# Turning small attention outputs on VectorE, feature-major queries and keys, and an earlier weight quantisation, in an eight-core transformer block

## What was changed

Keys and queries of the first attention are projected feature-major. A 0/1 matrix `blk` sums the squares of a head's 16 features by matmul: for the keys the result is spread over features (`ksum_ps`), for the queries it lands row-major as 128x16 (`qsum_ps`). Keys are scaled by their inverse root where `kT2` is written; the queries' inverse root multiplies the scores after the maximum is subtracted, half 0 on GpSimd, half 1 on VectorE. The order of features within the small heads is another, so that the normalised output is turned by 32x32 block transposes on VectorE, straight into `oT`; `turn` and its PSUM bank go. The value bias enters by a one-row matmul, the output bias is added to `xT` by GpSimd ahead of time instead of by matmuls, `shift1` is copied out by ScalarE and biased by GpSimd, pieces of `ada` change places, and the second half of gate and up is quantised ahead of the last group of heads.

```diff
-        "w_qv1": (P, 2, KD, D)                    # one load
+        "w_qv1": (2, P, KD, D), "b_v2": (1, D)    # loads in_w_q1, in_w_v1, in_b_v2
@@ GpSimd
+                if made == "w1_apply_made":
+                    pool.wait_ge(sem("shifted1"), 1)
+                    pool.wait_ge(sem("qr_made"), 1)
+                    G.tensor_tensor(sc[:, 0:H // 2, :], sc[:, 0:H // 2, :], qr[:, 0:H // 2].unsqueeze(2).broadcast_to([P, H // 2, T]), ALU.mult
+                                    ).then_inc(sem("scaled1_0"), 1)
...
+                G.tensor_scalar(xT[:, k, :], xT[:, k, :], b_out[:, k:k + 1], None, ALU.add).then_inc(sem("x_biased"), 1)
...
+            G.tensor_tensor(shift1, shift1, ada_b[:, 0:D], ALU.add).then_inc(sem("mod_kept_shift1"), 1)
@@ TensorE, first attention
-                last = mm(k_ps, xn[:, k, :], w_qkv1[:, K1, k, :], start=(k == 0), stop=(k == KD - 1))
-            last.then_inc(sem("qk_made"), 1)
-            accumulate(q_ps, [(xn[:, k, :], w_qkv1[:, Q1, k, :]) for k in range(KD)]).then_inc(sem("qk_made"), 1)
+                for m in range(KD):
+                    last = mm(kT_ps[:, m, :], w_qkv1[:, K1, k, m * P:(m + 1) * P], xn[:, k, :], start=(k == 0), stop=(k == KD - 1))
...
+            keep_warm(1, 7)
+            for m in range(KD):
+                pe.wait_ge(sem("k_squared"), m + 1)
+                mm(ksum_ps[:, m, :], blk[:, :], ksq[:, m, :], start=True, stop=True).then_inc(sem("ksum_made"), 1)
+            loaded(pe, "in_w_q1")
+            for m in range(KD):
+                last = accumulate(qT_ps[:, m, :], [(w_qkv1[:, Q1, k, m * P:(m + 1) * P], xn[:, k, :]) for k in range(KD)])
...
+            def sum_queries():                    # between the two halves of the first scores
+                pe.wait_ge(sem("q_squared"), 1)
+                for m in range(KD):
+                    last = mm(qsum_ps[:, :, m, :], qsq[:, m, :], blk[:, 0:P:HD].rearrange("p (g r) -> p g r", r=2), start=True, stop=True)
...
-            keep_warm(3, 7)
-            for n, c in enumerate((1, 0)):
-                pe.wait_ge(sem("qkn_made"), n + 1)
-                for k in range(KD):
-                    last = tr(qkT_ps[c][:, k, :], qk[:, (c * KD + k) * P:(c * KD + k + 1) * P], ident[:, :])
-            keep_warm(1, 7)
@@ TensorE, after head_out
-            ada(0, 0, 1)
-            turn(1)
-            ada(0, 1, 2)
+            ada(0, 0, 2).then_inc(sem("shift1_made"), 1)
...
-            ada(0, 2, 3)
+            mm(v_ps[1], ones[0:1, :], b_v2[0:1, :], start=True, stop=False)
             scores(2)
...
-            ada(0, 3, 4).then_inc(sem("mod_made0"), 1)
+            ada(2, 0, 1)
             for c in range(2):
                 mm(y2_ps[c], xT[:, c, :], ident[:, :], start=True, stop=False)
-                mm(y2_ps[c], ones[0:1, :], b_out[0:1, COLS[c]], start=False, stop=False)
             head_out(2)
-            ada(2, 0, 1)
-            turn(2)
-            ada(2, 1, 2).then_inc(sem("mod_made_scale2"), 1)
+            ada(0, 2, 4).then_inc(sem("scale1_raw"), 1)
...
+            ada(2, 1, 2).then_inc(sem("mod_made_scale2"), 1)
             ada(1, 0, 4).then_inc(sem("mod_made1"), 1)
@@ ScalarE
-                f(sq[:, cols], src, ACT.Square)                       # row-major, 128x256, twice
-                inverse_root(hr[:, cols], hr[:, cols], HD, eps6, f"hr_made{n}")
+                f(ksq[:, m, :], kT_ps[:, m, :], ACT.Square).then_inc(sem("k_squared"), 1)
+            inverse_root(kr[:, :, :], ksum_ps, HD, eps6, "kr_made")   # 128x256
+            f(qT[:, :, :], qT_ps, ACT.Copy).then_inc(sem("qT_kept1"), 1)
+            f(qsq[:, :, :], qT[:, :, :], ACT.Square).then_inc(sem("q_squared"), 1)
+            inverse_root(qr[:, :], qsum_ps.rearrange("p g k r -> p (g k r)"), HD, eps6, "qr_made")   # 128x16
@@ VectorE
-                V.tensor_reduce(hr[:, hs], heads(sq[:, cols]), AX.X, ALU.add)
-                V.tensor_tensor(heads(qk[:, cols]), heads(src), hr[:, hs].unsqueeze(2).broadcast_to([P, H, HD]), ALU.mult)
-                V.tensor_scalar(kT2[:, :, :, e, :], by_seq(qkT_ps[1]), kscale[:, e:e + 1], None, ALU.mult)
+                V.scalar_tensor_tensor(kT2[:, :, :, e, :], kT_ps.rearrange("p k (b t) -> p k b t", t=T), kscale[:, e:e + 1],
+                                       by_seq(kr[:, :, :]), ALU.mult, ALU.mult).then_inc(sem("kT_kept1"), 1)
...
+                        V.tensor_tensor(sc[:, hs, :], sc[:, hs, :], qr[:, hs].unsqueeze(2).broadcast_to([P, H // 2, T]), ALU.mult
+                                        ).then_inc(sem("scaled1_1"), 1)
...
+                V.transpose(oT[:, :, :].rearrange("p k n -> p (k n)"), on[:, :]).then_inc(sem(f"oT_kept{l}"), 1)
-            V.tensor_copy(oT[:, :, :].rearrange("p r (b t) -> p b r t", t=T), oT_ps).then_inc(sem("oT_kept1"), 1)
...
+                if g == 3:
+                    for step in range(3):
+                        quantise(1, step)
                 keep_q(g)
...
-            for piece in (1, 2):
-                for step in range(3):
-                    quantise(piece, step)
+            for step in range(3):
+                quantise(2, step)
```

More of the change, by code:

```diff
@@ L42 @@
 PACK1 = {"xT": KD * N, "cond": KD * B, "b_emb": 2 * KD, "g_norm": KD, "gq": 1, "gk": 1, "even": 1, "odd": 1,
-         "b_qk2": 2 * KD, "b_v2": KD}
-ROWS = {"ada_b": 6 * D, "b_out": D, "out_b": D, "ffn_b2": D, "norm_w": D}
+         "b_qk2": 2 * KD, "b_out": KD}
+ROWS = {"ada_b": 6 * D, "out_b": D, "ffn_b2": D, "norm_w": D}
 PACK3 = {"qkv_b": 3 * H, "ffn_b1": KF}
@@ L62 @@
 SHAPES = {
-    "pack1": (P, N1), "pack3": (P, N3), "rows": (P, NR),
-    "w_emb": (2, P, KD, D), "w_k1": (P, KD, D), "w_qv1": (P, 2, KD, D), "w1_fold": (P, KD, D), "w1_apply": (P, KD, D), "w_k2": (P, KD, D), "w_qv2": (P, 2, KD, D), "w_out2": (P, KD, D),
+    "pack1": (P, N1), "pack3": (P, N3), "rows": (P, NR), "b_v2": (1, D),
+    "w_emb": (2, P, KD, D), "w_k1": (P, KD, D), "w_qv1": (2, P, KD, D), "w1_fold": (P, KD, D), "w1_apply": (P, KD, D), "w_k2": (P, KD, D), "w_qv2": (P, 2, KD, D), "w_out2": (P, KD, D),
     "ada_w": (NA, P, KD, ADA), "w_gate_up": (P, KD, 2 * F), "w_down": (P, KB, D),
@@ L83, in build @@
         pack1, pack3 = sb("pack1", [P, N1]), sb("pack3", [P, N3])
-        rows = sb("rows", [P, NR])
+        rows, b_v2 = sb("rows", [P, NR]), sb("b_v2", [1, D])
         def part(tile, at, name, k=None):
@@ L91, in build @@
         b_emb, g_norm, gq, gk = (part(pack1, AT1, n) for n in ("b_emb", "g_norm", "gq", "gk"))
-        even, odd, b_qk2, b_v2 = (part(pack1, AT1, n) for n in ("even", "odd", "b_qk2", "b_v2"))
-        ada_b, b_out, out_b, ffn_b2, norm_w = (part(rows, ATR, n) for n in ("ada_b", "b_out", "out_b", "ffn_b2", "norm_w"))
+        even, odd, b_qk2, b_out = (part(pack1, AT1, n) for n in ("even", "odd", "b_qk2", "b_out"))
+        ada_b, out_b, ffn_b2, norm_w = (part(rows, ATR, n) for n in ("ada_b", "out_b", "ffn_b2", "norm_w"))
         qkv_b, ffn_b1 = (part(pack3, AT3, n) for n in ("qkv_b", "ffn_b1"))
@@ L116, in build @@
         rstd0 = sb("rstd0", [P, N])
-        qk, sq = sb("qk", [P, 2 * D]), sb("sq", [P, 2 * D])
-        hr = sb("hr", [P, 2 * H])
+        kr, ksq, qsq = (sb(n, [P, KD, N]) for n in ("kr", "ksq", "qsq"))
+        qr = sb("qr", [P, H])
+        blk = sb("blk", [P, P])
         qT = sb("qT", [P, KD, N])
@@ L173, in build @@
         o_ps = bank(1, cols=HG * B * VW)
-        o_by = bank(1, HG, B, VW, cols=HG * B * VW)
-        oT_ps, o2T_ps = bank(3, B, 2, T, cols=B * 2 * T), bank(2, KD, N, cols=KD * N)
+        o_by = o_ps.rearrange("p (m s d) -> p m s d", s=2, d=VW)
+        o2T_ps = bank(2, KD, N, cols=KD * N)
         y2_ps, y2_all = [bank(4, cols=P), bank(5, cols=P)], ps[:, 4:6, 0:P]
-        K_COLS, Q_COLS, V_COLS = slice(D, 2 * D), slice(0, D), slice(2 * D, 3 * D)
-        FOLD_BANKS = (2, 0)
+        FOLD_BANKS = (2, 3)
         ada_ps, gate2_ps = [bank(0), bank(3), bank(2)], bank(6, cols=D)
@@ L210, in build @@
             ("in_w_k1", w_qkv1[:, K1, :, :], a["w_k1"]),
-            ("in_w_qv1", w_qkv1[:, Q1:V1 + 1, :, :], a["w_qv1"]),
+            ("in_w_q1", w_qkv1[:, Q1, :, :], a["w_qv1"][0]),
+            ("in_w_v1", w_qkv1[:, V1, :, :], a["w_qv1"][1]),
             ("in_w1_fold", w1_fold[:, :, :], a["w1_fold"]),
             ("in_w_k2", w_qkv2[:, K1, :, :], a["w_k2"]),
+            ("in_b_v2", b_v2[:, :], a["b_v2"]),
             ("in_w1_apply", w1_apply[:, :, :], a["w1_apply"]),
@@ L258, in _ @@
                             base=0, channel_multiplier=1).then_inc(sem("ident_made"), 1)
+            pool.wait_ge(sem("ones_set"), 1)
+            G.affine_select(blk[:, :].rearrange("p (h d) -> p h d", d=HD), ones[:, :].rearrange("p (h d) -> p h d", d=HD),
+                            pattern=[[-HD, P // HD], [0, HD]], compare_op=ALU.is_ge, fill=0.0, base=0, channel_multiplier=1
+                            ).then_inc(sem("blk_lower"), 1)
+            pool.wait_ge(sem("blk_lower"), 1)
```

(119 more changed lines are left out.)

22 lines of the change are left out of this document (10 added, 12 removed).

## The program it belongs to

```python
# first small attention ("cond"): 16 heads of 16 features
xn = rms_norm(x, g_norm) * (1 + scale) + shift        # scale, shift from cond
q, k, v = split(xn @ W_qkv)
q, k = rms_norm(q, g_q), rms_norm(k, g_k)             # over the 16 features of a head
o = softmax(q @ k.T * 16**-0.5) @ v
c = o + o @ W_out
# second small attention: 16 heads of 16, causal
x = x + softmax(causal(q2 @ k2.T / 4)) @ v2 @ w_out + b_out      # q2, k2, v2 = c @ w_qkv + b_qkv
# large stage: 16 heads of 128, then FFN with gelu, both under adaLN
shift1, scale1, gate1, shift2, scale2, gate2 = split(cond @ ada_w + ada_b)
x1 = layer_norm(x) * (1 + scale1) + shift1
y = x + gate1 * (attention(x1 @ qkv_w + qkv_b) @ out_w + out_b)
x2 = layer_norm(y) * (1 + scale2) + shift2
y = y + gate2 * (gelu(x2 @ ffn_w1 + b1) @ ffn_w2 + b2)
# last: ternary-weight FFN; activations and weights are quantised
h = relu(gate)**2 * up       # gate, up = bitlinear(rmsnorm(y) * w, w_gate_up)
out = x + bitlinear(h, w_down)
```

## The kernel as it stood

| what | before |
|---|---|
| median of 3 runs (lowest to highest) | 97.98 us (97.5 to 98.21) |
| profiled execution, its own time | 98.19 us |
| its span, slowest core | 96.5 us (cores: 93.8 to 96.5) |
| TensorE, VectorE, ScalarE, GpSimd busy | 87.1, 58.6, 32.2, 13.1 us |
| chain that ended last: TensorE, loads, VectorE, issue, ScalarE | 74%, 8%, 8%, 3%, 2% |
| granted TensorE clock, mean of a core | 0.964 to 1.0 |
| first scores begin; second scores begin; first layer norm's transposes begin | 14.80, 24.08, 35.11 us |
| three passes over the second half of gate and up, from 74.73 us | 0.95, 1.31, 0.93 us |

### Profiler output for the unedited kernel

How to read it: one execution, slowest core, us unless ns; L and a number is a source line. 1 busy time by engine, 2 the same in 40 slices (tenths; PEclk the granted TensorE clock), 3 DMA queues, 4 the chain that set the end, 5 groups by cost and what they waited for, 6 DMA issues and landing times.

```text
span 96.5 us, 2125 instructions; the slowest of 8 cores (93.8 to 96.5 us)
## 1 busy us (share of the span) xinstructions
PE 87.1 (90%) x847; PEld 66.4 (69%) x847; DVE 58.6 (61%) x162; ACT 32.2 (33%) x81; POOL 13.1 (14%) x37
## 2 busy tenths in 40 slices
PE   5977598999994989999999999999998999989980
PEld 2573537789972859689489959976884999434450
DVE  0772186623682465246559597277778997766961
ACT  5211085404340042237830921403007682205000
POOL 3775350030000004100000000000000910000000
PEclk9999999999999999999999999999999998888887
DMA  2999999999999999999999999200000000000001
GB/s 49 184 238 294 365 282 313 300 324 360 301 348 320 341 311 341 348 342 313 318 342 338 345 309 340 109 0 0 0 0 0 7 0 0 0 0 0 3 7 54
DMA packets 3898, 18.93 MB, mean 196 GB/s; under 512 B 560, under 2 KB 944, under 8 KB 2608
## 3 DMA queue, kind: packets, MB, share of 16 engines
q1 hardware_dynamic: 3744, 18.72, 61.0%
q10 hardware_dynamic: 144, 0.07, 0.2%
HBM read 18.65 MB, written 0.13 MB: 195 GB/s over the span
## 4 chain that ended last, share of the span: by engine, by line
PE 74%; DMA 8%; DVE 8%; issue 3%; ACT 2%; SPq 2%; DVEq 0%; ACTq 0%
PE ps L307 34%; DMA w_qkv<-in_w_qv 8%; PE ps L313 8%; PE ps L534 6%; PE ps L599 4%; PE ps L581 4%; PE ps L523 3%; PE ps L488 2%; PE ps L363 2%; SPq L242 2%; PE ps L513 2%; PE ps L389 2%; PE ps L379 1%; PE ps L543 1%; PE ps L456 1%
## 5 line engine op out<-in xcount | busy, mean ns | idle before, releaser
L313 PE MATMUL ps<-warm 128*128 128x512 bf16 x51 | 15.1, 445 | 1.1 <-POOL warm L251 1.1
L307 PE MATMUL ps<-xmT,w_qkv_g 128*128 128x128 f32 x112 | 13.4, 277 | 0.0
L307 PEld LDWEIGHTS ps<-xmT,w_qkv_g 128*128 128x128 f32 x112 | 12.8, 192 | 0.0
L313 PEld LDWEIGHTS ps<-warm 128*128 128x128 bf16 x51 | 5.5, 110 | 7.5 <-issue 5.4
L708 ACT ACTIVATE kh<-ps,pack 128x128 f32<-128x128 f32 x16 | 4.6, 368 | 9.4 <-PE ps L307 7.4
L307 PE MATMUL ps<-w_qkv_g,xmT 128*128 128x512 f32 x16 | 7.6, 599 | 0.0
L307 PE MATMUL ps<-ada_w,cond_rep 128*128 128x128 f32 (+1 forms) x36 | 7.0, 321 | 0.0
L907 DVE TENSOR_TENSOR qh<-ps,pack 128x512 f32<-128x512 f32 x4 | 2.8, 692 | 6.3 <-PE ps L307 6.3
L296 POOL TENSOR_TENSOR xc<-mod,rows 128x256 f32<-128x256 f32 x1 | 1.4, 1376 | 33.2 <-DVE mod L849 33.2
L534 PE MATMUL ps<-w_out,aT 128*128 128x256 f32 x24 | 5.9, 388 | 0.0
L307 PEld LDWEIGHTS ps<-ada_w,cond_rep 128*128 128x128 f32 x36 | 5.3, 190 | 0.6
(11 more groups left out here) (182 smaller groups left out, 155.2 us busy)
## 6 DMA issues: line engine op xcount, KB each, us to landing
w_qkv_g<-in_w_qkv SPq DMA_DIRECT2D x4, 1536.0 KB, 28.1
w_out<-in_w_out SPq DMA_DIRECT2D x2, 1024.0 KB, 34.9
w_ff<-in_w_ff SPq DMA_DIRECT2D x2, 1024.0 KB, 42.2
ada_w<-in_ada_w SPq DMA_DIRECT2D x3, 512.0 KB, 14.8
wgu<-in_w_gate_up SPq DMA_DIRECT2D x1, 1408.0 KB, 28.0
rows<-in_rows SPq DMA_DIRECT2D x1, 1280.0 KB, 14.2
w_qkv<-in_w_qv SPq DMA_DIRECT2D x2, 512.0 KB, 8.3
wdn<-in_w_down SPq DMA_DIRECT2D x1, 768.0 KB, 33.0
```

Of the source, the lines that this page charges most:

```text
L307: last = mm(dst, w, m, start=(k == 0), stop=(k == len(pairs) - 1))
L313: mm(ps[:, b, :], warm[:, :], warm[:, :].unsqueeze(1).broadcast_to([P, 4, P]), start=True, stop=True)
```

## Timing with the edit

Change in run time: -3.0%.

The changed kernel takes 94.99 us (median; 94.82 to 95.3) against 98.09 us for the kernel before (97.5 to 98.73): the ratio is 0.9704, with an interval of 0.9628 to 0.978. Measured a second time beside other kernels it was 95.06 us, ratio 0.9737 (0.9707 to 0.9768). So the change saves some 2.6 to 3.1 us; the forecast was 94.0 us (range 92.7 to 95.8), 4 us saved. Ratios, and the times of the kernel before given with a run, leave out executions in which one half of the chip was disturbed; the median of a run can hold them.

What follows compares the result with a forecast made beforehand. Up to the first layer norm one dependent chain of short steps bounds the kernel, from 36 to 68 us TensorE. The terms sum to minus 4.5 us, so 93.5; half the stall added gives 94.0 us, range 92.7 to 95.8.

Steps and rivals of the forecast that it cites:

- a stall that might come back: TensorE's 1.18 us stall in the second turn, like an interrupted instruction supply, may return elsewhere; half of it added.
- the second turn: Second attention, head output turned on VectorE instead of by matmuls, the 1.18 us stall included: minus 2.3 us.
- the first turn: First attention, turning on VectorE replaces matmuls of 0.68 us, a hand-over and a copy: minus 0.75 us.
- the first term: Start to first scores: feature-major projection drops reductions, multiplies, transposes and the keys' query-load wait; 14.80 to about 12.3, minus 2.5 us.
- scaling the scores: First attention's softmax: multiplying scores by the queries' roots, new on the path, partly beside VectorE's second half: plus 0.75 us.
- The output-bias matmuls: Small attentions: these matmuls, 0.41 us each, delayed the head outputs; without them minus 0.4 us.
- The larger `ada` block beside the layer norm: Before the large stage: one more `ada` piece ahead of the 1.73 us already filling the layer norm's wait: plus 0.6 us.
- Quantising earlier: Gives nothing at the end, where VectorE waited for TensorE; in the large stage 2.4 us of passes meet 2.31 idle: plus 0.1.
- The way to end slower that the prediction named: Small attentions: without fillers TensorE's clock drops, roughly 13 us of matmuls double, about 107 us; chance of slower 0.04.
- the large stage's weights: Large stage: its weights landed several microseconds before use, so it should move forward as a whole.

## Review

### Why the prediction was right in direction and too high in gain

The prediction said that the small attentions at the start are one dependent chain, so that time taken out there moves the rest forward as a whole, and forecast 94.0 us with a range of 92.7 to 95.8; 94.99 us was measured, against 98.09 before. Of the 4.5 us in its sum, before it added 0.5 us for a stall that might come back, 3.1 came.

- **The main cause of the 3 us is the turning of the two head outputs on VectorE.** The prediction gave the second turn 2.3 us, the stall of 1.18 us within it, and the first 0.75; the traces show 2.16 and 0.73, together 2.9 of the 3.5 us by which the slowest core's span fell. With only the turns moved, the kernel took 95.62 us, where the kernel before took 97.86 and 98.69 on the same chip. On all eight cores the first turn fell from 2.14 to 1.41 us, and the second from between 3.30 and 3.67 to 1.41.
- **The stall did not come back.** The prediction added half of it, 0.5 us, in case it did. In the kernel before it sits at a place in TensorE's instruction stream: eight filler matmuls more at the start moved it from after the 14th to after the 6th of the turn's 16 matmul records. Counted from the start, that is after the 341st matmul record in both. In the changed kernel, in a second profile of it, and with only the turns moved, TensorE had no such idle on any core. A likely reason stands in the traces: wherever the stall showed, the record after that place started 2.2 to 2.8 us after a packet on an instruction queue had started, and without the turns' short matmuls TensorE reaches the 341st record only 5.7 to 7.4 us after the packet's start. That the stall is a wait for this packet is inferred, not tried by itself, and the half of it that the prediction added was a guess either way. The Trainium skill ("Runtime: NRT & Kernel Launch", Instruction fetch mechanics) has instructions refilled in blocks of 16 KiB, with the crossing mostly hidden. The packet of 0.02 MB in this trace agrees with the block; if the stall of 1.18 us was that crossing, it was not hidden there.
- **The step that failed is the first term: first scores at 12.3 us, 2.5 us earlier.** They came at 13.12, 1.68 us earlier, and in the median of the eight cores 0.96 us earlier (13.96 to 13.00). The prediction gave no term to when the first projection begins, and counted one core's wait for a load as the kernel's own. The 14.80 us of the kernel before was read on its slowest core, which had waited 1.47 us for the load of query and value weights; other cores waited 0.3 to 0.5 us or not at all. That wait is on no core in the two profiles of the changed kernel, whose queries and values load separately (with only ScalarE's value copies moved, one core still waited 0.6 us), so from first projection to first scores the slowest core went from 6.73 to 4.12 us, 2.6 less. But the changed kernel's slowest core is another one, on which the embedding's weights came later: its first projection began at 9.00 us instead of 8.08. On a core without the wait, putting the first attention back to row-major takes 4.97 us from first projection to first scores, feature-major 4.12: 0.85 us of gain that is the kernel's whatever the loads do.
- **That gain is given back in the softmax, and for another reason than forecast.** The prediction charged 0.75 us for scaling the scores, from a GpSimd pass of 1.38 us. The loss is 0.82 us, but GpSimd's pass took 0.61 us: the pass of 1.38 us had run beside VectorE's quantising (below). On the path, by the timelines, lie the query sums of 0.56 us, put between the halves of the scores, and VectorE's own product of 0.50 us; ScalarE's three value copies (1.21 us) held the first exponential, and with them moved it started 0.47 us earlier, yet the head output ended only 0.1 us earlier. With keys and queries row-major again, which takes out the sums and both products together, the step took 3.76 us instead of 4.59; no run took them out one by one. The size was right by luck, the mechanism was not.
- **Feature-major keys and queries therefore bring little.** With them put back to row-major the kernel took 95.79 us, ratio 0.9737 (0.9608 to 0.9865), against 0.9704 for the whole change: an interval that holds both. By the timelines 0.85 us is gained and 0.83 lost where no load is waited for.
- **Smaller terms.** The output-bias matmuls were to give 0.4 us and gave 0.19: with them gone, TensorE waits 0.76 us for VectorE's transposes before the second head output. Another 0.10 was lost at the value bias's one-row matmul, which stands on the path with 0.62 us in place of an `ada` piece. The larger `ada` block beside the layer norm was to cost 0.6 and cost 0.23.
- **Quantising earlier was forecast to give nothing, and gave nothing.** With it put back the ratio was 0.9697 (0.9507 to 0.9888), and the end, from the first feed-forward matmul on, took 18.48 us in both kernels on cores at the full granted clock. The three passes, 2.4 us, filled an idle time of 2.3 us, and the time freed at the end turned into VectorE's waits for TensorE.
- **The way to end slower that the prediction named did not come.** It was that TensorE's clock falls to its lower level in the small attentions once the fillers are gone. Only 3 of the 51 fillers are gone, and on all eight cores of the changed kernel the granted clock is 1.00 (2.4 GHz) up to 75 us; from 9.0 to 13.1 us TensorE was busy for 3.8 of the 4.1 us.
- **The loads no longer leave much room.** The prediction said that the large stage's weights landed several microseconds before use, and in the kernel before no core waits for them. In a second profile of the changed kernel four of eight cores wait 0.2 to 0.5 us for the second group's weights, so on those cores part of the time saved is not kept.

### What to carry to other kernels

Where a result is transposed between two steps of a dependent chain, count the whole hand-over (TensorE's wait, its matmuls, the semaphore, the copy out of PSUM): here one VectorE block transpose of 0.46 us in its place saved 0.73 us in the first attention, and 1.02 in the second on the one core whose TensorE turn showed no stall (2.43 against 1.41 us). Before a term is built on the slowest core, read the same wait on the others: a load that is late on one core is not a property of the kernel. Where a whole stage moves forward, ask when its weights land: here up to 0.5 us went back into that wait. And moving work away from an engine pays only where that engine's next wait was not already for someone else.

### What the runs showed of the hardware

- A stall of TensorE that belongs to a place in its instruction stream: 0.9 to 1.2 us on all eight cores of the kernel before, moved by exactly eight matmuls when eight were added at the start. It ended 2.2 to 2.8 us after a packet on an instruction queue had started, in a run of very short matmuls (16 records take 0.68 us where nothing stalls); the other instruction packets of the run left no such gap.
- On two of the eight cores of the kernel before, TensorE's granted clock was 0.50, its lower level of 1.2 GHz, for 3.4 us, from 31.2 and 31.4 us on: 0.5 and 0.9 us after the stall, in which TensorE had stood idle for 1.2 and 1.1 us, had ended. On these cores the way from output projection to the large stage took 4.86 and 5.14 us instead of 3.70. No core of the changed kernel shows it there in either profile. The other six cores had the stall without it, so the stall alone does not bring it.
- GpSimd and VectorE slow each other. A GpSimd product of 128x256 took 0.61 us in the softmax, another of 128x256 took 0.73 us at 33 us, and one of the same form as the latter took 1.43 us beside VectorE's quantising of `w_down`. Two of those VectorE passes, the ones that write bf16, took 1.37 and 0.97 us there, and 0.96 and 0.56 us when, with the second half of gate and up quantised right ahead of them again, they ran after GpSimd had finished; the first, f32 to f32, took 1.01 us either way. The Trainium skill ("Advanced Engine Details and Errata", VectorE Performance Modes) says that VectorE's second SBUF port is shared with GpSimd, so that GpSimd's instructions and VectorE's two-port ones block each other. This trace agrees in that both grow longer; which port they met at it does not show. The three GpSimd passes, from its timeline of the changed kernel:

```profile
14.87 0.61 POOL L293 TENSOR_TENSOR sc<-sc,qr 128x256 f32<-128x256 f32 x1 [3.15 <-ACT qr L656]
...
33.27 0.73 POOL L309 TENSOR_TENSOR xg<-mod,rows 128x256 f32<-128x256 f32 x1 [11.73 <-DVE mod L874]
...
71.33 1.43 POOL L316 TENSOR_TENSOR xc<-mod,rows 128x256 f32<-128x256 f32 x1 [33.24 <-DVE mod L874]
```

- From 75.2 us to its end the slowest core of the changed kernel ran at a granted clock of 0.81, between the two levels, and from the first feed-forward matmul on took 20.2 us; six other cores of the same profile, at 1.00 up to 89 us, took 18.5. Which core is slowest is set as much by this as by the loads at the start.
